# b1 as a row of W1, and nine expert tiles run while the last images pass

### Which function is being tuned?

```python
h = edge(x)                                     # 8 images, 256 tokens of 256
h = h + attention(layernorm(h))                 # 16 heads of 16 tokens in an image
z = layernorm(h)
scores = softmax(z @ Wg.T); top 2, normalised -> comb
for e in range(8):
    u = z @ W1[e].T + b1[e]                     # 256 -> 1024
    a, b = split(u, 2)
    out = out + ((a * sigmoid(b)) @ Wo.T + bo) * comb[..., e]
h = h + out
```

### What was edited?

The normalised rows z of a token add up to zero, so that the last of the 256 columns is minus the sum of the others. The change subtracts the last row of each expert's W1 from its other 255 rows (VectorE, w1_base; the same for Wg), writes a constant 1 into column 255 of the rows, and puts b1 in the place of the last row of W1. The chunk that holds it is loaded in transfers of 112, 15 and 1 rows, and the row to subtract comes by a broadcast; the loads of b1 in the drain are gone. The two additions of b1 in each tile are gone, ScalarE's tanh reads the product from PSUM, and VectorE multiplies a from PSUM.

The first nine tiles (SOON) are whole tiles of rows of the first four images alone. Their table is made in step 7, and they run from step 8 on, between the work of the last images; the other 30 follow when all rows are scattered and the paddings are written. The splits of W1 are moved to earlier steps (SPLIT_AT), and the addition of bo times the weights to the residual goes from GpSimd to VectorE. Buffers are laid out anew: the ones that ScalarE writes lie in three tiles.

```diff
 LEAST_TILES = IMAGES * SIZE * TOP // P
+SOON_IMAGES = 4
+SOON = -(-(SOON_IMAGES * SIZE * TOP - EXPERTS * (P - 1)) // P)
+LATE = MAX_TILES - SOON
...
     PIECES = 4
-    SPLIT_AT = [(0, 1), (2, 3), (4, 5), (6, 7), (8,), (9,), (10,), (11,), (12,), (13,), (14, 15)]
+    SPLIT_AT = [(0, 1), (2, 3), (4, 5), (6, 7), (8, 9), (10, 11), (12,), (13,), (14,), (15,), ()]
...
-        return w1T[(c % KD) * P:(c % KD + 1) * P, c // KD, :]
+    def w1_in_of(c):
+
+        return 16 * (1, 3)[c % KD] * (c // NW + 1)
+
+    def base_of(e):
+        return base_late[:, :] if e == EXPERTS - 1 else base[e % 2]
...
-        def load_b1(experts):
-            for e in experts:
-                sp.dma_start(b1_all[:, e * 2 * H:(e + 1) * 2 * H], b1[e].partition_broadcast(P)).then_inc(S["b1_in"], 16)
-
...
             if c >= NW:
                 sp.wait_ge(S["w1_hi_made"], c - NW + 1)
-            sp.dma_start(w1_raw(c), w1_chunk(c)).then_inc(w1_in[c % NW], 16)
+            e, k = divmod(c, KD)
+            if k == 0:
+                if e == EXPERTS - 1:
+                    sp.wait_ge(S["conv_done"], 2 * IMAGES)
+                elif e >= 2:
+                    sp.wait_ge(S["w1_based"], KD * (e - 1))
+                sp.dma_start(base_of(e), w1T[D - 1, e, :].partition_broadcast(P)).then_inc(base_in[e % 2], 16)
+                sp.dma_start(w1_raw(c), w1T[0:P, e, :]).then_inc(w1_in[c % NW], 16)
+            else:
+
+                for lo, hi in ((0, P - 16), (P - 16, P - 1)):
+                    sp.dma_start(w1_raw(c)[lo:hi], w1T[P + lo:P + hi, e, :]).then_inc(w1_in[c % NW], 16)
+                sp.dma_start(w1_raw(c)[P - 1:P], b1[e:e + 1, :]).then_inc(w1_in[c % NW], 16)
...
             if s == IMAGES:
 
-                sp.wait_ge(S["xT_done"], IMAGES)
                 sp.wait_ge(S["conv_done"], 2 * IMAGES)
-                sp.wait_ge(S["v_made"], IMAGES)
-                load_b1(range(0, EXPERTS - 1))
+                sp.wait_ge(S["tables_made"], 1)
+                for n in range(NX):
+                    sp.wait_ge(scattered[n], 16 * 4 * len(range(n, SOON_IMAGES, NX)))
+                for j in range(2):
+                    load_rows(sp, row_of(sp, j), j)
             if s == IMAGES + 1:
-                sp.wait_ge(scattered[(NX - 1) % NX], 64 * scatters(NX - 1))
-                load_b1(range(EXPERTS - 1, EXPERTS))
-
...
+        for j in range(4, 7):
+            load_next(j)
         sp.wait_ge(S["pads_set"], 1)
         for e in range(0, EXPERTS, 2):
             zero_behind(sp, e)
-        first_rows(sp, 0)
...
+        sp.wait_ge(S["tables_made"], 2)
+        sp.wait_ge(S["regions_zeroed"], 16 * (MAX_TILES - LEAST_TILES))
+        sp.wait_ge(padded[0], 16 * EXPERTS // 2)
+        sp.wait_ge(padded[1], 16 * EXPERTS // 2)
+        for n in range(NX):
+            sp.wait_ge(scattered[n], 16 * 4 * scatters(n))
+        for j in range(SOON, SOON + 4):
+            load_next(j)
         sp.wait_ge(S["counts_made"], 1)
...
-            act.wait_ge(w1_in[c % NW], 16 * (c // NW + 1))
+            act.wait_ge(S["w1_based"], c + 1)
             act.activation(w1_hi[:, c * 2 * H:(c + 1) * 2 * H], w1_raw(c), ACT.Copy).then_inc(S["w1_hi_made"], 1)
...
+        def e_gate(j, p, b, first=False):
+            act.wait_ge(S["e_b_done"], j + 1)
+            if not first:
+                act.wait_ge(S["e_out_made"], j - 1)
+            act.activation(e_b[:, p], b[:, :], ACT.Tanh, scale=0.5).then_inc(S["e_sig_made"], 1)
 
...
         u = IMAGES - 1
         scatter(u - 3)
         inverse_deviation(1, u - 1, "mv2_made", "rstd2_made")
         set_tokens(u - 1)
-        split_low(CHUNKS - 4)
+        split_low(CHUNKS - 2)
         scatter(u - 2)
         inverse_deviation(1, u, "mv2_made", "rstd2_made")
         set_tokens(u)
-        split_low(CHUNKS - 3)
+        e_scatter(0)
+        split_low(CHUNKS - 1)
+        e_scatter(1)
         scatter(u - 1)
+        e_scatter(2)
         scatter(u)
-        split_low(CHUNKS - 2)
-        split_low(CHUNKS - 1)
...
-            if j >= MAX_TILES - 1 - TILES and (MAX_TILES - 1 - j) % 2 == 0 and j < MAX_TILES - 1:
-                c_bias((j - (MAX_TILES - 1 - TILES)) // 2)
-        pool.wait_ge(S["c_res_late"], 16 * TILES // 2)
-        for t in range(TILES // 2, TILES):
-            c_bias(t)
+        for j in range(3, MAX_TILES):
+            e_scatter(j)
 
...
+        def w1_base(c):
+
+            e, k = divmod(c, KD)
+            dve.wait_ge(w1_in[c % NW], w1_in_of(c))
+            dve.wait_ge(base_in[e % 2], 16 * (e // 2 + 1))
+            rows = slice(0, P - k)
+            dve.tensor_tensor(w1_raw(c)[rows], w1_raw(c)[rows], base_of(e)[rows], ALU.subtract).then_inc(S["w1_based"], 1)
+
...
+        def e_product(j, p, a):
+            dve.wait_ge(S["e_sig_made"], j + 1)
+            dve.wait_ge(S["e_a_done"], j + 1)
+            if j >= 4:
+                dve.wait_ge(e_stored[j % 4], 16 * (j // 4))
+            dve.scalar_tensor_tensor(e_out[j % 4], e_b[:, p], 1.0, a[:, :], ALU.add, ALU.mult).then_inc(S["e_out_made"], 1)
...
+        def soon_table():
+
+            settle()
+            step(dve.tensor_scalar(rows_i[:, :], rows_i[:, :], P.bit_length() - 1, None, ALU.logical_shift_right))
+            step(dve.tensor_copy(tiles_f[:, :], rows_i[:, :]))
+            step(dve.tensor_tensor_scan(ends[:, :], one8[:, :], tiles_f[:, :], 0.0, ALU.mult, ALU.add))
...
+            if s < IMAGES:
+                for c in SPLIT_AT[s]:
+                    w1_base(c)
+            if s == SOON_IMAGES + 3:
+                soon_table()
+            if s == IMAGES:
+                w1_base(CHUNKS - 2)
+            if s == IMAGES + 1:
+                e_low(1, 1, soon_et[1])
+                e_product(0, 0, ps_a[0])
+            if s == IMAGES + 2:
+                e_low(3, 1, soon_et[1])
+                e_product(2, 0, ps_a[0])
...
-
-        def e_gate(j, p, b, stored, first=False):
-            off = dve.value_load(tab_b[0:1, ds(j, 1)], min_val=0, max_val=(EXPERTS - 1) * 2 * H)
-            dve.wait_ge(S["e_b_done"], j + 1)
-            if not first or j >= 2:
-                dve.wait_ge(S["e_out_made"], j - 1)
-            dve.tensor_tensor(e_b[:, p], ps_b[p][:, :], b1_all[:, ds(off + H, H)], ALU.add).then_inc(S["e_b_made"], 1)
-            dve.wait_ge(S["e_a_done"], j + 1)
-            if not first:
-                dve.wait_ge(e_stored[b], stored)
-            dve.tensor_tensor(e_a[b], ps_a[p][:, :], b1_all[:, ds(off, H)], ALU.add).then_inc(S["e_a_read"], 1)
-            dve.wait_ge(S["e_a_read"], j + 1)
-            dve.wait_ge(S["e_sig_made"], j + 1)
-            dve.scalar_tensor_tensor(e_a[b], e_b[:, p], 1.0, e_a[b], ALU.add, ALU.mult).then_inc(S["e_out_made"], 1)
-
...
+        def c_bias(t):
+
+            dve.wait_ge(c_res[t % 2], 16 * (t // 2 + 1))
+            row = res_in[:, t * D:(t + 1) * D]
+            dve.scalar_tensor_tensor(row, bo_all[:, :], wsum[:, t:t + 1], row, ALU.mult, ALU.add).then_inc(S["c_biased"], 1)
+
+        e_low(SOON, 1, ps_et[1])
+        for j in range(SOON, MAX_TILES):
             if j + 1 < MAX_TILES:
-                e_low(j + 1, (j + 1) % 2)
-            e_gate(j, j % 2, j % 4, 16 * QUADS)
+                e_low(j + 1, (j + 1) % 2, ps_et[(j + 1) % 2])
+            e_product(j, j % 2, ps_a[j % 2])
+            t = j - SOON - 8
+            if 0 <= t < TILES:
+                c_bias(t)
+            if j == MAX_TILES - 3:
+                dve.wait_ge(S["wo_hi"], 1)
...
+            if s in (IMAGES + 1, IMAGES + 2):
+                j = 2 * (s - IMAGES) - 1
+                need = chunks_for(j)
+                soon_gate_half(j, 1, need)
...
                 project(u, 1, ps_k, "k_done")
+                if s == IMAGES:
+                    e_transpose(0, 0, soon_et[0])
...
+                if s == IMAGES:
+                    pe.wait_ge(S["h_made"], 2 * IMAGES)
+                    need = chunks_for(0)
+                    soon_gate_half(0, 0, need)
...
-            if s >= IMAGES and live(s - 2):
+            if s == IMAGES:
                 xn2_transpose(s - 2)
-            if not live(s - 1) and live(s - 3):
+                soon_half(0, 0, need)
+                e_transpose(1, 1, soon_et[1])
+            if s == IMAGES + 1:
+                soon_half(1, 1, need)
+                e_transpose(2, 0, soon_et[0])
+                need = chunks_for(2)
+                soon_gate_half(2, 0, need)
+                soon_half(2, 0, need)
+                e_transpose(3, 1, soon_et[1])
                 rank(s - 3)
...
+                xn2_transpose(s - 2)
+            if s == IMAGES + 2:
+                soon_half(3, 1, need)
+                e_transpose(4, 0, soon_et[0])
+                rank(s - 3)
+
...
+        for j in range(4, SOON):
+            need = chunks_for(j)
+            if 4 < j < SOON - 1:
+                e_transpose(j + 1, (j + 1) % 2, soon_et[(j + 1) % 2])
+            soon_gate_half(j, j % 2, need)
+            soon_half(j, j % 2, need)
+            if j == 4:
```

(156 more changed lines are left out.)

220 lines of the change are left out of this document (134 added, 86 removed).

### Where does the old version spend its time?

One profiled execution on the slowest core, in us unless ns is written; L12 is line 12 of the kernel. 1 busy time (PEld: TensorE's weight loads), 2 busy tenths in 40 slices (PEclk: granted clock), 3 DMA queues, 4 the chain that ended last, 5 costly groups with the idle time before them and its releaser, 6 DMA issues.

```text
span 320.0 us, 6559 instructions
## 1 busy us (share of the span) xinstructions
PE 266.3 (83%) x1507; PEld 226.3 (71%) x1508; DVE 229.3 (72%) x658; ACT 130.9 (41%) x269; POOL 184.9 (58%) x276
## 2 busy tenths in 40 slices
PE   0376999998999988330299999999999999869996
PEld 0244988987889878230188887877878788559996
DVE  4934575987688576536158888888888988858894
ACT  1322758654674574340022332332332333246661
POOL 0006669698788788878413233233277777788820
PEclk9997999999999999955589999999999999969999
DMA  6665475265442661798224544564544443399922
GB/s 198 179 249 163 184 247 158 76 218 172 148 133 77 226 198 66 216 363 293 89 69 133 172 140 142 179 198 148 174 139 148 148 164 132 137 374 383 402 84 70
DMA packets 32884, 57.51 MB, mean 180 GB/s; under 512 B 4766, under 2 KB 23982, under 8 KB 32622
## 3 DMA queue, kind: packets, MB, share of 16 engines
q1 hardware_dynamic: 24256, 39.76, 38.9%
q0 software_dynamic: 4656, 14.46, 12.0%
q10 hardware_dynamic: 3950, 3.04, 3.0%
HBM read 38.45 MB, written 20.63 MB: 185 GB/s over the span
## 4 chain that ended last, share of the span: by engine, by line
PE 61%; POOL 12%; DMA 8%; DVE 7%; issue 5%; SPq 4%; ACT 2%; DVEq 0%; ACTq 0%; POOLq 0%
PE bank L1234 31%; PE both L1266 8%; PE both L1094 6%; POOL rows_in L659 5%; PE bank L1103 4%; PE both L1219 3%; POOL w_lo L630 2%; PE bank L1258 2%; SPq L365 2%; PE bank L1192 2%; POOL rstd L645 2%; DMA w_raw<-w1T 2%; DMA pair<-by_token 1%; DMA work<-consts 1%; DMA rows_in<-pads 1%
## 5 line engine op out<-in xcount | busy, mean ns | idle before, releaser
L1234 PE MATMUL bank<-w_hi,xT 128*128 x312 | 107.4, 409 | 1.4 <-DVE xT L1013 1.4
L1234 PEld LDWEIGHTS bank<-w_hi,xT 128*128 128x128 f32 x312 | 59.2, 190 | 14.9 <-issue 2.1
L1234 PE MATMUL bank<-w_lo,xT 128*128 x156 | 62.2, 399 | 0.0
L563 ACT ACTIVATE e_b<-e_b 128x512 f32<-128x512 f32 x39 | 24.7, 633 | 84.5 <-DVE e_b L1021 84.5
L1094 PE MATMUL both<-gray_r,front_w 128*128 128x512 f32 x144 | 42.3, 444 | 15.3 <-DVE gray_r L779 15.3
L630 POOL TENSOR_TENSOR w_lo<-w_raw,w_hi 128x256 fp32r<-128x256 f32 x64 | 48.7, 793 | 0.0
L1094 PEld LDWEIGHTS both<-gray_r,front_w 128*128 128x128 f32 x144 | 29.3, 212 | 21.6 <-issue 12.8
L710 POOL DMA_INDIRECT by_token<-e_a,work x20 | 19.5, 977 | 38.2 <-DVE work L1011 37.2
L710 POOL DMA_INDIRECT by_token<-work x19 | 18.6, 976 | 27.4 <-DVE work L1011 25.6
L1021 DVE TENSOR_TENSOR e_b<-bank,b_all 128x512 f32<-128x512 f32 x39 | 26.9, 691 | 9.8 <-issue 5.2
L1234 PEld LDWEIGHTS bank<-w_lo,xT 128*128 128x128 f32 x156 | 29.9, 192 | 5.4
(11 more groups left out here) (147 smaller groups left out, 511.6 us busy)
## 6 DMA issues: line engine op xcount, KB each, us to landing
w_raw<-w1T SPq DMA_DIRECT2D x16, 512.0 KB, 4.3
pair<-by_token SPq DMA_DIRECT2D x16, 512.0 KB, 6.1
shared<-x SPq DMA_DIRECT2D x8, 768.0 KB, 6.9
e_in<-rows_in SPq DMA_DIRECT2D x38, 129.0 KB, 2.1
b_all<-b SPq DMA_DIRECT2D x8, 512.0 KB, 9.2
resid<-work SPq DMA_DIRECT2D x8, 256.0 KB, 3.8
work<-resid SPq DMA_DIRECT2D x16, 128.0 KB, 2.4
out<-result ACTq DMA_DIRECT2D x16, 128.0 KB, 2.6
```

Source lines behind the costliest of these rows:

```text
L563: act.activation(e_b[:, p], e_b[:, p], ACT.Tanh, scale=0.5).then_inc(S["e_sig_made"], 1)
L1234: last = pe.matmul(ps[:, :], xT_e[:, p, g, k, :], (w1_hi, w1_lo)[f][:, ds(off + k * 2 * H + col, H)], start=(n == 0), stop=(n == 3 * KD - 1))
```

### How long did it take before?

| | before |
|---|---|
| time, median of 3 runs | 320.92 us (320.91 to 322.87) |
| time of the profiled execution | 321.79 us |
| span of its trace | 320.0 us |
| TensorE (PE) busy | 266.3 us, 83% |
| VectorE (DVE) busy | 229.3 us, 72% |
| GpSimd (POOL) busy | 184.9 us, 58% |
| ScalarE (ACT) busy | 130.9 us, 41% |

### What was expected?

Bounds in turn: nearly full TensorE while images pass, the last images' work in the drain with TensorE mostly idle, then TensorE over 39 expert tiles. 320.9 - 27.2 - 3.5 + 9 + 9 = 308.2; predicted 308 us, between 298 and 320.

### Did it help?

Change in run time: +3.1%.

| | before | changed |
|---|---|---|
| time, median of 4 runs | 321.59 us (320.91 to 322.87) | 335.25 us (330.16 to 337.57) |
| ratio | 1 | 1.031, 95% interval 1.020 to 1.043 |
| time and span of the profiled execution | 321.79, 320.0 us | 333.53, 331.7 us |
| TensorE, VectorE busy | 266.3, 229.3 us | 276.1, 205.0 us |
| GpSimd, ScalarE busy | 184.9, 130.9 us | 153.0, 133.6 us |

A forecast was written before the change was run, and what follows sets the result against it.

The forecast's parts named there:

- Nine tiles at 3.02 us leave the loop: Stretch behind the drain, paced by TensorE: nine of 39 expert tiles move into the drain, 27.2 us less.
- The bias work of GpSimd leaves the end: Between the last scatters: GpSimd's bias work of 3.9 us goes, about 3.5 us of it on the path.
- VectorE's two additions per tile are worth nothing by themselves: Expert tiles: the two bias additions leave VectorE, which was not the limit there, so no gain by itself.
- The image steps grow by 9 us: While images pass: some 19 us of VectorE subtractions, two more GpSimd splittings and five-issue loads cost 9 us in all.
- The drain grows by 9 us: Drain: tiles queue on TensorE and GpSimd ahead of the last transposes, ranks and scatters; 9 us more.
- strongest way to the other side: VectorE binds image steps (all 19 us appear), nine tiles delay last scatters by 18 us: 327 us; slower at all 0.09.

### Why was the prediction wrong?

The prediction was 308 us, from four terms; the kernel took 335.25 us. The two gains came out about as large as predicted. The two costs, 9 us each, were mis-sized: together the stretches grew by 43.3 us.

- Nine tiles at 3.02 us leave the loop, -27.2 us: right. From the loop's first transpose to the end of its last tile the stretch fell from 121.7 to 95.1 us, 26.6 less.
- The bias work of GpSimd leaves the end, -3.5 us: about right. The last stage fell from 41.1 to 36.1 us, and TensorE's wait between the last tile and the stage's first transpose from 3.8 to 1.6. Part of the rest is the clock: the stage's first 12 products with Wo took 2.93 us before, where the granted clock was 0.65 from 285 to 290 us, and 1.69 now, where it was 1.00. That VectorE's two additions per tile are worth nothing by themselves held too: a tile takes 3.03 us without them.
- The image steps grow by 9 us: this step failed. From the start to the end of the last image's q and k projection they grew by 21.2. The prediction counted 19 us of new VectorE work and, since VectorE had been busy 63 of 87 us, let 9 us stand for all of it, two more splits and the new loads. But the traces show each step as a chain across engines, and the free time of an engine does not help where the chain needs it. With only 8 of 1024 columns subtracted, the last image's halo (the transfers of border rows that its edge filter waits for) was issued 9.6 us earlier, at 105.1 in place of 114.7 us. Part of this lies on GpSimd, whose slowing the estimate left out: beside the subtractions its split pieces took 935 ns each, without them 788, near the 793 of before. Loading W1 as before gave another 2.5 us at that halo, and the two low splits moved forward were worth 3.4 when put back. With the subtraction and the high split later in the queues the kernel took 333.6 us, so moving them there brought nothing. The last 5 us arose behind the last halo (30.6 us from there to the end of the last projection, 25.7 before). There the table for the nine tiles, which the prediction put at nothing, stands in the chain with 2.6 us; the rest was not taken apart.
- The drain grows by 9 us: this step failed too. From that projection to the first transpose of the tile loop it grew by 22.1. The prediction reckoned with tiles queued ahead of the last image's work, and that part was near: with the first four tiles taken out from ahead of it, the paddings were issued 9.7 us earlier. What it left out lies behind the paddings: there the loop's first transpose followed after 22.5 us in place of 11.1. Of this 4.2 us came from paddings strung out between tiles: issued together ahead of tile 4's gate, they let the loop begin that much sooner. Some 7 us are left, in which TensorE runs the rest of the nine tiles up to the loop, one of them at a granted clock of 0.50 in 5.5 us in place of 2.8: what remained of the nine was longer than the wait that it should fill. That is read from the trace; no run isolates it.

The clock has a share that no run isolates. TensorE's granted clock stood at 1.00 from 32 us to the end of the last projection before the change. In the changed kernel TensorE worked 0.7 us of the three from 89 to 92, and the clock was 0.51 from 92 to 98, nearly all of it the lower of its two levels (1.2 and 2.4 GHz). Up to the end of the last projection TensorE was busy 110.0 us in place of 102.8.

The main cause of the outcome is that making b1 a row of W1 costs more than is left of what the nine tiles bring. With the subtraction cut to 8 columns, W1 loaded as before, and all else of the change kept, the kernel took 0.980 times the time of before (0.974 to 0.985) instead of 1.031 (1.020 to 1.043): 16.7 us. The gain that was expected, 27 us of tiles, was there; the drain gave 22 of it back, since the tiles delayed the very work that the other tiles wait for and outlasted the wait behind it. The last projection still ended 8.3 us later than before the change when W1 was treated as before. With 5 us from the last stage, too little was left to pay for b1. That kernel leaves b1 out altogether; nine early tiles with b1 added as before the change were not run.

The prediction's strongest way to the other side, image steps bound by VectorE and tiles that delay the last scatters, was given 327 us, from 19 and 18 us, and being slower at all a chance of 0.09. It named both stretches that grew, and its sizes are close to the 21.2 and 22.1 us measured, but in part by luck: the subtraction accounts for 9.6 us of the one and the delay by tiles for 9.7 of the other.

### What carries over to other kernels?

Work that is taken out of a loop which another engine paces brings nothing there, and here its price was paid in a stretch where every step is a chain: before adding to such a stretch, ask at which link the new work stands, and not how busy the engine is. When work is moved into a gap, look at what ends the gap: if it is the chain that the moved work is queued ahead of, the end of the gap moves back too, here by 9.7 us for four tiles of some 3 us. Then ask whether the filling is longer than the wait that is left. Put the few transfers that later work waits for ahead of the filling, but not ahead of the filling's own first step.

### What did the runs show of the hardware?

VectorE's subtraction of two SBUF tiles and GpSimd's subtraction slow each other: GpSimd's 128x256 pieces took 935 ns on average in the changed kernel, 788 with the VectorE work cut to 8 columns, and 772 where the two were moved apart in time (with VectorE's 128x1024 at 1204 in place of 1429 ns). Short VectorE instructions are held up too; these rows of the changed kernel's timeline (start, duration) show a conversion of four numbers per partition beside a split:

```profile
162.47 2.24 DVE L930 CAST best_f<-best_at 128x4 f32<-128x4 uint32 x1
162.55 2.80 POOL L674 TENSOR_TENSOR w_lo<-w_raw,w_hi 128x256 fp32r<-128x256 f32 x4
```

The same conversion took 0.14 us at 135.8 us, with no split beside it. In four other runs it fell beside the split of this image too and took 2.23 to 2.25 us; in the two where it did not, 0.17. "SBUF — State Buffer" of the Trainium skill, in the section "Who interferes with whom", counts conversions among the instructions that can contend with GpSimd; the row agrees.
